# Constant addition and leaky step of the attention logits: in the softmax stage, or group by group in the spread before it

## The diff under test

In spreads 0 to 2 DVE adds the constant of the next layer: for the self logits in the instruction that copied them out of PSUM, for the edge logits in an instruction of its own one turn later. It takes the leaky step for the group's four tiles, in one or two instructions for each kind of logit (two where the four tiles cross a boundary of CT = 7 tiles). The result goes to a tile that stays allocated, leaky_later. The softmax stages of layers 1 to 3 lose both additions and the leaky steps, and PE's wait for them; layer 0 stays as it was.

```diff
--- before.py
+++ after.py
@@ -701,11 +701,13 @@
 
         got_mem.close()
 
+        leaky_later = []
+
         def softmax_weights(l):
 
 
             with ExitStack() as st:
-                leaky = mem(st, f"leaky_{l}", [P, 2, CT, Q])
+                leaky = mem(st, f"leaky_{l}", [P, 2, CT, Q]) if l == 0 else leaky_later[0]
                 logit = mem(st, f"logit_{l}", [Q, 2, CE])
                 fwd = mem(st, f"fwd_{l}", [Q, CE])
                 rev = mem(st, f"rev_{l}", [Q, CE])
@@ -785,9 +787,7 @@
 
                     for n, start in enumerate((-BIG, 0.0)):
                         link(v.memset(chain[:, n], start))
-                    for n, e in enumerate((edge[:, :, D:ROW], self_logit[:])):
-                        if l > 0:
-                            link(v.tensor_tensor(e, e, const_logit[:, l].unsqueeze(1).broadcast_to([P, TILES, H]), ALU.add))
+                    for n, e in enumerate((edge[:, :, D:ROW], self_logit[:]) if l == 0 else ()):
                         for b in range(CT):
                             of = e[:, b:TILES:CT]
                             v.scalar_tensor_tensor(out=leaky[:, n, b].rearrange("p (s h) -> p s h", h=H), in0=of, scalar=SLOPE,
@@ -867,7 +867,8 @@
                 @block.tensor
                 def _(t):
                     for n in range(2):
-                        t.wait_ge(leaky_ready, CT * (n + 1))
+                        if l == 0:
+                            t.wait_ge(leaky_ready, CT * (n + 1))
                         for b in range(CT):
                             last = t.transpose(bank[2 * n + b // 4][0:Q, (b % 4) * P:(b % 4 + 1) * P], leaky[:, n, b], ident[:])
                             if b == 3:
@@ -1126,6 +1127,7 @@
                 wide_ready = sem(st, f"wide_ready_{l}")
                 dst_in_psum = sem(st, f"dst_in_psum_{l}")
                 self_ready = sem(st, f"self_ready_{l}")
+                logit_ready = sem(st, f"next_logit_ready_{l}")
                 sp_paced = sem(st, f"sp_paced2_{l}")
                 act_paced = sem(st, f"act_paced2_{l}")
                 block = st.enter_context(nc.Block(no_gpsimd_drain=True))
@@ -1211,7 +1213,8 @@
 
                 @block.vector
                 def _(v):
-                    for signal in (ended_ready, spread_out, self_ready):
+                    here_const = const_logit[:, l + 1].unsqueeze(1).broadcast_to([P, TPG, H])
+                    for signal in (ended_ready, spread_out, self_ready, logit_ready):
                         v.sem_inc(signal, AHEAD)
                     v.memset(h_new[:, 1, 0:1], 0.0).then_inc(sp_paced, 1)
 
@@ -1235,7 +1238,29 @@
                         v.wait_ge(dst_in_psum, at(k))
                         v.tensor_tensor(edge[:, tiles, 0:D], edge[:, tiles, 0:D], here[:, :, 0:D], ALU.subtract)
                         v.tensor_tensor(edge[:, tiles, D:ROW], edge[:, tiles, D:ROW], here[:, :, D:D + H], ALU.add)
-                        v.tensor_scalar(self_logit[:, tiles], here[:, :, D + H:], 0.0, None, ALU.add).then_inc(self_ready, 1)
+                        v.tensor_tensor(self_logit[:, tiles], here[:, :, D + H:], here_const, ALU.add).then_inc(self_ready, 1)
+
+
+
+                    def leaky_step(n, logits, g):
+                        first = TPG * g
+                        while first < TPG * g + TPG:
+                            chunk, b = divmod(first, CT)
+                            count = min(CT - b, TPG * g + TPG - first)
+                            of = logits[:, first:first + count]
+                            v.scalar_tensor_tensor(out=leaky_later[0][:, n, b:b + count, chunk * H:(chunk + 1) * H], in0=of, scalar=SLOPE, in1=of,
+                                                   op0=ALU.mult, op1=ALU.max)
+                            first += count
+
+                    def weigh_self(k, g, s, turn):
+                        tiles = bass.ds(g * TPG, TPG)
+                        v.wait_ge(self_ready, at(k))
+                        v.tensor_tensor(edge[:, tiles, D:ROW], edge[:, tiles, D:ROW], here_const, ALU.add).then_inc(logit_ready, 1)
+                        leaky_step(1, self_logit, g)
+
+                    def weigh_edge(k, g, s, turn):
+                        v.wait_ge(logit_ready, at(k))
+                        leaky_step(0, edge[:, :, D:ROW], g)
 
                     def n_sum(k, g, s, turn):
                         v.wait_ge(nodes_in[s], turn * 16 + 16)
@@ -1269,7 +1294,7 @@
                     v.memset(x1_out[:, :, :, D:2 * D], 0.0).then_inc(ones_set, 1)
                     v.wait_ge(ones_set, 3)
                     pipelined(v, ((3, some(n_normalize)), (1, end), (5, some(n_finish)), (1, back), (3, combine), (2, some(n_variance)),
-                                  (1, some(n_sum)), (1, some(n_center))), down=True, lead=5, slots=SLOTS)
+                                  (1, some(n_sum)), (1, some(n_center)), (4, weigh_self), (5, weigh_edge)), down=True, lead=6, slots=SLOTS)
 
                 @block.scalar
                 def _(s_):
@@ -1306,6 +1331,7 @@
             messages(l)
             if l == 0:
                 index_mem.close()
+                leaky_later.append(mem(layer_mem, "leaky_later", [P, 2, CT, Q]))
             if l < L - 1:
                 spread(l)
                 retire_signals()
```

## The program it belongs to

```python
fs = (h @ W).reshape(N_NODES, H, D)               # H = 4 heads, D = 64
el = jnp.einsum('nhd,hd->nh', fs, al)
er = jnp.einsum('nhd,hd->nh', fs, ar)
e = jax.nn.leaky_relu(el[src_e] + er[dst_e], 0.2) # edges and one self loop a node
m = jax.ops.segment_max(e, dst_e, num_segments=N_NODES)
ex = jnp.exp(e - m[dst_e])
alpha = ex / jax.ops.segment_sum(ex, dst_e, num_segments=N_NODES)[dst_e]
msg = alpha[:, :, None] * fs[src_e]
rst = jax.ops.segment_sum(msg, dst_e, num_segments=N_NODES) + b.reshape(1, H, D)
h = rst.sum(axis=1)
```

## Baseline

| | |
|---|---|
| time, median of 3 runs | 3313.68 us (3310.18 to 3321.99) |
| profiled execution, its own time | 3305.08 us |
| its span | 3303.3 us |
| DVE busy | 2001.8 us (61%), 3639 instructions |
| PE busy | 2070.7 us (63%) |
| POOL busy | 1826.9 us (55%) |
| ACT busy | 1133.4 us (34%) |
| mean granted clock of PE | 0.715 |

### One profiled run, no edit

How to read it: one execution, slowest core, us unless ns; L and a number is a source line. 1 busy time by engine, 2 the same in 40 slices (tenths; PEclk the granted TensorE clock), 3 DMA queues, 4 the chain that set the end, 5 groups by cost and what they waited for, 6 DMA issues and landing times. The chain is left out here.

```text
span 3303.3 us, 39501 instructions
## 1 busy us (share of the span) xinstructions
PE 2070.7 (63%) x11638; PEld 1544.0 (47%) x11638; DVE 2001.8 (61%) x3639; ACT 1133.4 (34%) x2352; POOL 1826.9 (55%) x1749
## 2 busy tenths in 40 slices
PE   1444444458956867957765976765996887411088
PEld 0333333346734535835544854543763554200087
DVE  3444445568645548745547755546984666766577
ACT  0222222233422213412211422221323544665488
POOL 5555555535555463645552655553666555367668
PEclk9665555568967557966666976665996888655599
DMA  2233332331134320123430123331232222122276
GB/s 48 79 83 85 85 85 76 87 86 43 61 69 99 92 48 24 64 58 94 102 71 14 64 57 90 98 84 18 84 96 54 64 61 61 41 61 73 65 252 216
DMA packets 336391, 255.36 MB, mean 77 GB/s; under 512 B 175781, under 2 KB 284642, under 8 KB 336157
## 3 DMA queue, kind: packets, MB, share of 16 engines
q1 hardware_dynamic: 287900, 202.20, 20.5%
q0 software_dynamic: 43904, 48.80, 7.8%
q10 hardware_dynamic: 4372, 1.82, 0.2%
HBM read 132.21 MB, written 124.48 MB: 78 GB/s over the span
## 5 line engine op out<-in xcount | busy, mean ns | idle before, releaser
L1142 POOL DMA_INDIRECT edge<-table,row_of_source x588 | 559.3, 951 | 470.7 <-DVE h_new L1228 243.5
L944 POOL TENSOR_TENSOR scaled<-edge 128x512 f32<-128x512 f32 x196 | 300.6, 1548 | 300.2 <-PEq L1055 152.7
L1005 DVE TENSOR_TENSOR_SCAN wide<-keep,wide,banks 64x256 f32<-64x256 uint8 x392 | 291.9, 745 | 112.6 <-issue 67.7
L208 POOL DMA_INDIRECT edge<-in_x_dram,src_row x196 | 190.9, 974 | 235.4 <-DMA x_dst<-got 158.2
L1205 PE MATMUL banks<-w_node,n_norm_t 65*128 65x64 f32 x784 | 165.4, 381 | 233.9 <-issue 130.9
L1183 PE MATMUL banks<-wide,w_row 128*64 128x512 f32 x294 | 257.8, 978 | 52.7 <-DVE h_new L1228 30.9
L1035 ACT ACTIVATE scaled_t<-banks 128x1024 f32<-128x1024 f32 x196 | 193.2, 1022 | 275.4 <-PE banks L1064 275.4
L1622 POOL DMA_INDIRECT node_rows<-rows_conv,scatter_row x196 | 199.9, 1020 | 138.2 <-issue 77.2
L1190 PEld LDWEIGHTS banks<-w_edge_full,wide 128*128 128x128 f32 x1176 | 221.0, 280 | 112.4 <-issue 100.8
L1370 POOL DMA_INDIRECT edge<-table,row_of_x x196 | 194.1, 990 | 142.5 <-DVE h_new_last L1467 77.7
L1205 PEld LDWEIGHTS banks<-w_node,n_norm_t 65*128 65x128 f32 x784 | 152.9, 290 | 241.6 <-issue 135.8
(11 more groups left out here) (301 smaller groups left out, 4621.8 us busy)
## 6 DMA issues: line engine op xcount, KB each, us to landing
node_rows<-x_out SPq DMA_DIRECT2D x97, 256.0 KB
wide<-node_rows SPq DMA_DIRECT2D x48, 512.0 KB, 4.6
table<-chain_rows SPq DMA_DIRECT2D x147, 136.0 KB
table<-rows SPq DMA_DIRECT2D x147, 136.0 KB, 1.9
nodes<-in_x_dram SPq DMA_DIRECT2D x97, 128.0 KB
table<-x_out SPq DMA_DIRECT2D x97, 128.0 KB
out_dram<-n_soft SPq DMA_DIRECT2D x48, 256.0 KB, 3.0
sources<-src_pad SPq DMA_DIRECT2D x49, 196.0 KB
```

Source lines behind the costliest of these rows:

```text
L208: pool.indirect_dma_start(out=to, out_offset=None, in_=x, in_offset=bass.IndirectOffsetOnAxis(ap=rows[:, tile:tile + 1], axis=0),).then_in ...
L944: pool.tensor_tensor(scaled[:, s, SHARE:], edge[:, mine, 0:D].unsqueeze(2).broadcast_to([P, TPG - SHARE, H, D]), inner(edge[:, mine, D:ROW ...
L1005: v.tensor_tensor_scan(out=wide[0:D, bass.ds(first + 1, HALF_E)], data0=keep[:, s, half * HALF_E:(half + 1) * HALF_E], data1=bank[2 + s][h ...
L1142: pool.indirect_dma_start(out=edge[:, at_tile], out_offset=None, in_=tables[l], in_offset=bass.IndirectOffsetOnAxis(ap=row_of_source[:, at ...
```

## On the chip

Run time stayed within half a per cent, up by 0.42%.

Over 42 runs of each kernel the median went from 3313.0 us to 3326.23 us: ratio 1.0042, 95% interval 1.0029 to 1.0055, so 14 us slower. The forecast was 3310 us, within 3297 to 3325 us. Single runs scatter widely (3290.46 to 3335.19 us before, 3309.37 to 3342.69 us after); the two profiled executions, 3305.08 and 3305.73 us, are almost level, so their traces tell what moved, and the medians how much. The measured time lies 1 us above the upper end of the forecast's range.

The account below looks back on a forecast made before the run. It took DVE work that nothing overlaps to hold up the softmax stages of layers 1 to 3, and DVE's idle time to absorb most new spread work: 3313.7 - 7.8 + 5, about 3311, with a better clock 3310 us, range 3297 to 3325.

Parts of the forecast that it names:

- The savings: Softmax stages of layers 1 to 3: without DVE work before the transposes, the first scan comes 3.1 us earlier in each.
- The end of the first spread: End of a spread: grows by the last group's addition and two or three leaky steps, say 0.5 us.
- the net: Earlier scan less the longer end of the spread: 2.6 us a layer, 7.8 us in all.
- The microsecond for a better clock of the transposes: TensorE's transposes in the softmax stages may run at a better clock right behind the spread's matmuls: a microsecond or so.
- The amount of new DVE work: Three spreads: additions and leaky steps add about 0.35 us a group, 17 us a spread, 51 us of DVE work.
- the term of 5 us for the spreads: Spread loops: new steps at the tail mostly fill DVE's wait; 10% on the path, 5 us in all, an estimate.
- The wait: Head of the spread loop: DVE idles 69.5 us before 22 normalizations, waiting on ScalarE and transfers.
- My strongest way to the other side: Spread's tight loop of scan, load and gather: 40% of the 51 us shows, 3326 us; chance of slower 0.21.

## Looking back

### Why the prediction was wrong

**The main cause.** The change put 567 small instructions into the spreads, four on average into each of the 49 groups of a spread. In the node groups (the first 32 or 33, which carry node work as well) such an instruction cost some 70 ns, measured with nine in each, however idle its engine is. With the shorter softmax stages kept and nothing added to the spreads the kernel is at 0.9954 of before; the additions and steps in the spreads cost 0.88%, 29 us, and turn 15 us of savings into 14 us of loss. With nine small steps in each node group the kernel was 63 us above the savings alone, with nine in each of the other groups 7 us, which is not clear of the noise. One DVE instruction of the same 0.78 us a node group cost nothing (ratio 0.9929), and nine small DVE instructions that touch nothing else cost as much again as the nine real ones (1.0164). So it is number, not time, and not the operands. Why the number counts is not shown.

**The savings: right.** I said that the scan would come 3.1 us earlier in each of three softmax stages. By the traces the stages are 3.05, 3.14 and 3.14 us shorter. The end of the first spread grew by 0.7 us, where I had put 0.5. I had the net at 7.8 us; the kernel with the savings alone gained 15 us, with an interval of 9 to 21. The microsecond for a better clock of the transposes was not there: the granted clock over them was 0.50 before and after.

**The amount of new DVE work: right.** I said 0.35 us a group and 51 us in all. DVE's busy time rose by 32.1 us, and 14.2 us left the softmax stages (two additions of 0.98 us or so and two times 1.39 us, in three layers), so 46 us came in.

**The step that failed** is the term of 5 us for the spreads: that the new steps, at the tail of the loop body in front of a wait of 69.5 us in 22 normalizations, mostly fill this wait, so that 10% of their time is on the path. Their price was 29 us, and it goes by their number. Three readings led there:

- The idle time before an instruction was taken as room. DVE idles because TensorE's transposes arrive late, and how late was assumed to be independent of how many instructions DVE runs. It is not: with nine more small instructions a node group, the idle time before the normalization was 278.5 us against 276.4 us with none, although they took some 0.75 us a group. With one instruction of that length a group it fell to 189.9 us, as I had assumed.
- The average over short and long groups hid where the time goes. From one scan to the next, short node groups stay at 5.6 us with or without the steps; the long ones, every second or third, go from a median of 9.33 to 10.80 us with nine steps. With the change's own four or so the median of the one trace is 9.30 us, so that its smaller loss is placed there by analogy, not by its trace.
- The wait was said to be for ScalarE and transfers. In the long group below its origin is TensorE.

A long group of the kernel before, in its timeline:

```profile
1036.35 0.65 PE L1198 MATMUL banks<-ident,n_norm 128*65 128x128 f32 x4
...
1037.30 0.63 ACT L1281 ACTIVATE wide<-h_new 64x512 f32<-64x512 f32 x1 [2.38 <-issue]
...
1038.35 0.42 DVE L1247 SCALAR_TENSOR_TENSOR n_norm<-n_stat,nodes 128x256 f32<-128x256 f32 x1
...
1041.68 0.94 POOL L1142 DMA_INDIRECT edge<-table,row_of_source  x1 [0.31 <-issue]
1042.90 0.59 ACT L1297 ACTIVATE n_norm_t<-banks 65x512 f32<-65x512 f32 x1 [4.96 <-remote]
...
1043.95 0.43 DVE L1257 SCALAR_TENSOR_TENSOR n_norm<-n_norm,n_stat 128x256 f32<-128x256 f32 x1 [5.17 <-issue]
```

and the last signals of TensorE in it, from the trace's record of semaphore changes, beside the end at which each operation is drawn:

```
operation (line)          drawn end    signal
node products (L1205)     1035.42      1036.78
weights (L1183)           1036.42      1039.28
transposes (L1198)        1037.01      1042.88
edge side (L1190)         1037.85      1044.38
```

The copy at 1042.90 follows the signal at 1042.88, so the row's "remote" is TensorE: its signals in this group come up to 6.5 us after the drawn ends. In the short group after it (scan to scan 5.6 us) the signals of the node products and of the weights, 1045.52 and 1047.42, come 0.01 us after the drawn ends. The Trainium skill, "Perfetto Trace Analysis", section "Summary: the profiler window per engine type", says that the end of a TensorE instruction in a profile is an estimate; the trace agrees, with up to 6.5 us between the drawn end and the signal.

**What the late signals need.** With half of the gathers of rows by POOL left out no node group after the first four is long (ratio 0.8902), and the price of nine steps falls from 63 to 26 us. So more than half of their price comes with the gathers and the long groups. That kernel also has a higher granted clock (0.85 against 0.63 from 950 to 1080 us), and no run separates the two; but long groups occur at 0.50 as well as at 0.82. My strongest way to the other side, 40% of the new DVE time on the path and 3326 us, hit the time, but not by its mechanism: the same time in one instruction is free.

**What stays open** is what holds TensorE's work up in a long group, and why the number of instructions on DVE, and by the medians also on ScalarE, makes it worse. The number of instruction fetches does not explain it: the profile counts 117 packets of the instruction queue q14 with the savings alone, 124 with nine steps in the node groups and 122 with nine in the others, but the prices of the last two are 63 and 7 us. One candidate is the recording itself, since each timed execution also left its span and clock. What the traces show is that semaphore changes are missing from the record: it has 25841 of them with the savings alone and 28264 with half of the gathers left out, although that kernel makes 4704 fewer (16 for each of 294 gathers). But the gaps do not mark the long groups: before the change 53% of DVE's and ScalarE's signals in long node groups have no record, and 49% in short ones. Whether the loss exists without any recording is not known.

### What to carry to other kernels

Idle time in front of an instruction is room only if what ends it does not depend on the work put in, nor on the number of instructions it comes in: find who is late and why, and look at short and long turns apart before filling it. Where transfers and signals already run late, count instructions and not only their time: work that is one instruction a stage should not become four a group, and if it must move, move it in few large pieces. Judge such a change by medians of many runs: here two single executions differed by 0.65 us and the medians by 13 us.

### What was not expected of the hardware

- Nine small DVE instructions (156 ns each by the profile, started some 80 ns apart) cost 2.1% of the kernel in 99 groups, one of 778 ns in each of them nothing (the two on different chips).
- Nine small ScalarE instructions a group, on an engine that stands idle for 1.52 us behind them, cost 1.3% by the medians; one trace hardly shows it.
- TensorE's signals came up to 6.5 us after the drawn end of the work in a long group of 9.3 us, and those of the short group after it within 0.01 us.
- Two of four gathers a group left out took 10.5% off the kernel (0.9954 to 0.8902), although POOL was busy only 186.21 of 343.00 us of a spread in the kernel before. With them out the clock that TensorE was granted rose too, so the gain is not that of POOL's time alone.
